# Three of four streams' share transposes as a step ahead of the experts, with order of steps and constants' matmuls redrawn

**Trace summary.** How to read it: one execution, slowest core, us unless ns; L and a number is a source line. 1 busy time by engine, 2 the same in 40 slices (tenths; PEclk the granted TensorE clock), 3 DMA queues, 4 the chain that set the end, 5 groups by cost and what they waited for, 6 DMA issues and landing times.

```text
span 338.7 us, 6870 instructions; the slowest of 8 cores (334.0 to 338.7 us)
## 1 busy us (share of the span) xinstructions
PE 317.1 (94%) x2547; PEld 250.3 (74%) x2547; DVE 215.0 (63%) x625; ACT 185.9 (55%) x392; POOL 97.7 (29%) x225
## 2 busy tenths in 40 slices
PE   5599998998799999999999999999999899999995
PEld 3499996997765454555799978999878486665695
DVE  3747578347888868534666778336877556344685
ACT  2536432335656474888745423262255878889731
POOL 4010016002520232535201135001168753731000
PEclk9879999999999999999999999999999789999999
DMA  7991000000000000000000000000000000000001
GB/s 136 349 309 69 3 0 2 1 2 1 2 0 0 2 3 0 2 0 2 2 1 2 2 0 2 0 2 2 0 2 0 3 0 3 2 1 2 2 15 49
DMA packets 2049, 8.25 MB, mean 24 GB/s; under 512 B 224, under 2 KB 992, under 8 KB 1760
## 3 DMA queue, kind: packets, MB, share of 16 engines
q1 hardware_dynamic: 2016, 7.81, 7.6%
HBM read 7.28 MB, written 0.52 MB: 23 GB/s over the span
## 4 chain that ended last, share of the span: by engine, by line
PE 79%; DVE 11%; ACT 4%; issue 3%; POOL 1%; DVEq 0%; ACTq 0%; POOLq 0%
PE psum L556 7%; PE psum L559 6%; PE psum L557 6%; PE psum L935 6%; PE psum L657 5%; PE psum L669 5%; PE psum L927 5%; PE psum L795 5%; PE psum L741 4%; PE psum L779 4%; PE psum L544 3%; PE psum L910 3%; PE psum L536 3%; DVE big_r L1589 3%; PE psum L696 3%
## 5 line engine op out<-in xcount | busy, mean ns | idle before, releaser
L1240 POOL TENSOR_TENSOR rstd<-var_eps,minus_half 128x2 f32<-128x2 f32 (+1 forms) x24 | 18.2, 762 | 113.7 <-DVE var_eps L1363 113.6
L1589 DVE TENSOR_REDUCE big_r<-psum 128x4 fp32r<-128x1024 f32 x32 | 38.0, 1222 | 11.9 <-PE psum L748 11.7
L935 PE MATMUL psum<-ones_r 128*128 128x512 f32 x99 | 37.3, 455 | 4.9 <-POOL expert_no L1233 3.9
L556 PE MATMUL psum<-big_r,rW_halves 128*128 128x256 f32 x128 | 37.8, 296 | 2.2 <-issue 2.2
L559 PE MATMUL psum<-big_r,rW_halves 128*128 128x256 f32 x128 | 36.8, 288 | 0.0
L557 PE MATMUL psum<-big_r,rW_halves 128*128 128x256 f32 x128 | 36.8, 288 | 0.0
L556 PEld LDWEIGHTS psum<-big_r,rW_halves 128*128 128x128 f32 x128 | 25.2, 197 | 2.8 <-issue 2.8
L557 PEld LDWEIGHTS psum<-big_r,rW_halves 128*128 128x128 f32 x128 | 25.2, 197 | 0.0
L559 PEld LDWEIGHTS psum<-big_r,rW_halves 128*128 128x128 f32 x128 | 25.2, 197 | 0.0
L935 PEld LDWEIGHTS psum<-ones_r 128*128 128x128 f32 x99 | 18.3, 202 | 9.2 <-POOL expert_no L1233 3.9
L1382 DVE TENSOR_SCALAR xn<-x,mean_var,rstd 128x128 f32<-128x128 f32 x48 | 18.6, 486 | 9.9 <-POOL rstd L1240 9.9
(11 more groups left out here) (218 smaller groups left out, 832.3 us busy)
## 6 DMA issues: line engine op xcount, KB each, us to landing
w_expert<-w_expert_dram SPq DMA_DIRECT2D x2, 2048.0 KB, 19.9
kT<-w_router_dram SPq DMA_DIRECT2D x2, 512.0 KB, 10.4
qT<-w_quantised_dram SPq DMA_DIRECT2D x1, 576.0 KB, 22.3
w_dense<-w_dense_dram SPq DMA_DIRECT2D x1, 544.0 KB, 22.4
out_dram<-x SPq DMA_DIRECT2D x4, 128.0 KB, 1.7
x<-x_dram SPq DMA_DIRECT2D x1, 384.0 KB, 6.2
kT<-w_router_dram SPq DMA_DIRECT2D x1, 256.0 KB, 3.6
x<-x_dram SPq DMA_DIRECT2D x1, 128.0 KB, 2.7
```

The source lines that it names most:

```text
L556: pe.matmul(o, weights[0], high, start=start, stop=False)
L935: pe.matmul(out, ones_r[:, :], ones_r[:, None, :].to_broadcast([P, PSF // P, P]), start=True, stop=True, skip_group_check=True)
L1240: pool.tensor_tensor(rstd[s][:, 0:rows, :], var_eps[s][:, 0:rows, :], minus_half[:, 0:rows, :], ALU.pow) \
L1589: dve.tensor_reduce(qs[s][:, t, 4 * m:4 * m + 4, USED:USED + 1], cols("row_max", s, n, 0, 0, 2 * PSF).rearrange("p (g k) -> p g k", g=KV), ...
```

**Old kernel.**

| what | value |
|---|---|
| time, median of 3 executions | 339.3 us (338.53 to 351.26) |
| profiled execution: time, span of its slowest core (0) | 340.51 us, 338.7 us |
| spans of the 8 cores | 334.0 to 338.7 us |
| TensorE (PE) busy on core 0 | 317.1 us, 94% of the span |
| VectorE (DVE), ScalarE (ACT), GpSimd (POOL) busy | 63%, 55%, 29% |
| share of PE in the chain that ended last | 79% |
| constants' matmuls (L935) | 99, 37.3 us of busy time |

**Task.**

```python
def _L0_ffn_ref(x, rW1, rb1, rW2, rb2, rW3, rb3, eW1, eb1, eW2, eb2):
    ...
    capacity = int(T / E * CAPACITY_FACTOR)                 # 256 / 8 * 1.25 = 40
    h = jax.nn.relu(x @ rW1 + rb1)                          # 128 -> 512
    h = jax.nn.relu(h @ rW2 + rb2)                          # 512 -> 512
    scales = jax.nn.softmax(h @ rW3 + rb3, axis=-1)         # 8 experts
    topk_scales, topk_experts = jax.lax.top_k(scales, k)    # k = 2
    ...
    dispatched = dispatched.at[e_flat, b_idx, pos_c].set(jnp.where(keep[..., None], x_rep, 0.0), mode='drop')
    hh = jax.nn.relu(jnp.einsum('ebnc,ech->ebnh', dispatched, eW1) + eb1[:, None, None, :])
    eout = jnp.einsum('ebnh,ehc->ebnc', hh, eW2) + eb2[:, None, None, :]
    gathered = eout[e_flat, b_idx, pos_c]
    gathered = jnp.where(keep[..., None], gathered, 0.0).reshape(B, T, k, C)
    return jnp.sum(topk_scales[..., None] * gathered, axis=2)
...
x = x + 0.5 * _L0_ffn_ref(_layernorm(x), ...)               # stretch 0, experts 0
x = x + _L0_attn_ref(_layernorm(x), ...)                    # 16 query heads, 4 key heads, softmax
x = x + 0.5 * _L0_ffn_ref(_layernorm(x), ...)               # stretch 1 to experts 1
x = x + 0.5 * _L1_ffn_ref(_layernorm(x), ...)               # gated, 384 hidden
x = x + _L1_attn_ref(_layernorm(x), ...)                    # "resonance": tanh instead of softmax
x = x + 0.5 * _L1_ffn_ref(_layernorm(x), ...)
```

**Modification.**

`share_t` becomes a step of a stream's own list, between `share_of` and the experts, for all streams but one: `LATE` keeps stream 3 behind the first experts and stream 2 behind the second. The three strings of `MERGE` are new, and so are the numbers of `EXTRA` (99 constants' matmuls before; 113 after, besides the 6 of `AT_START`, which was 0). By stretch the numbers of `EXTRA` go from 21, 27 and 51 to 28, 30 and 55. No instruction's shape changes, and the transposes are as many as before.

```diff
@@ -77,7 +77,7 @@
 
 
 MOE = ["stats", "norm", "norm_t", "router1", "router2", "logits", "logits_sum", "choose", "prefix", "weigh", "dispatch", "share_of",
-       "experts", "slots", "combine"]
+       "share_t", "experts", "slots", "combine"]
 WINDOW = ["stats", "norm", "norm_t", "qkv", "stack_t"] + ["row_max"] * 8 + ["stack_t"] \
     + ["window"] * (UNITS + 1) + ["context_t", "heads_t", "project"]
 GATED = ["stats", "norm", "norm_t", "gate_up", "down"]
@@ -90,28 +90,31 @@
 
 
 MERGE = (
-    ("0040303444312200002310233312212230203221332200111310011331211132"),
-    ("404200322021110240231031320000310310030110202011011011003130031313312330112321332112233120322310"
-     "2210003311220132230231032313000231122321132013002331120311203232321122332200322"),
-    ("101101303101011010030311203313101223112113113003120021032200202032000313223310223230321001133322"
-     "323320320232122320321212"),
+    ("0040303442432003210013201330012222320322130321211001312121133113201"),
+    ("044200322012110240312013320030001031003111010101301301200331213101210133301122323231323120322103"
+     "2200013311220132230132033210320022132131132103112330021300121132320032322332012232"),
+    ("101130103101011012003031103313101223111321113003210200322010022032003013223301232321113330322310"
+     "223222303032122321320202"),
 )
 
-AT_START = 0
-EXTRA = {("norm_t", 0, 0): 7, ("router1", 0, 0): 1, ("norm_t", 3, 0): 6, ("logits_sum", 2, 0): 1,
-         ("prefix", 1, 0): 2, ("prefix", 3, 0): 2, ("dispatch", 3, 0): 2, ("experts", 0, 0): 1,
-         ("slots", 2, 0): 3, ("combine", 0, 0): 1, ("qkv", 2, 0): 1, ("stack_t", 0, 0): 3,
-         ("norm_t", 1, 1): 1, ("row_max", 0, 0): 1, ("row_max", 0, 1): 1, ("stack_t", 1, 0): 3,
-         ("heads_t", 0, 0): 1, ("project", 0, 0): 1, ("context_t", 1, 0): 1, ("project", 1, 0): 1,
-         ("heads_t", 3, 0): 1, ("norm_t", 1, 2): 1, ("prefix", 3, 1): 1, ("dispatch", 3, 1): 3,
-         ("dispatch", 2, 1): 2, ("experts", 0, 1): 1, ("slots", 1, 1): 1, ("slots", 0, 1): 2,
-         ("gate_up", 1, 0): 4, ("norm_t", 0, 3): 2, ("gate_up", 0, 0): 2, ("combine", 3, 1): 5,
-         ("slots", 2, 1): 1, ("norm_t2", 1, 0): 3, ("qkv1", 1, 0): 3, ("norm_t2", 0, 0): 3,
-         ("norm_t", 3, 3): 3, ("gate_up", 3, 0): 3, ("split1", 1, 0): 1, ("down", 3, 0): 2,
-         ("resonance", 1, 2): 2, ("norm_t", 2, 3): 1, ("split1", 0, 0): 1, ("qkv1", 3, 0): 1,
-         ("resonance", 1, 5): 1, ("resonance", 0, 1): 1, ("resonance", 0, 2): 2, ("resonance", 1, 7): 1,
-         ("gate_t", 3, 0): 1, ("resonance", 3, 0): 1, ("gate_t", 2, 0): 1, ("gate_up", 0, 1): 1,
-         ("project1", 2, 0): 1}
+LATE = ((3,), (2,), ())
+
+AT_START = 6
+EXTRA = {("norm_t", 0, 0): 7, ("router1", 0, 0): 3, ("norm_t", 3, 0): 8, ("router2", 0, 0): 2,
+         ("logits_sum", 1, 0): 1, ("dispatch", 2, 0): 1, ("prefix", 1, 0): 3, ("dispatch", 3, 0): 2,
+         ("share_t", 1, 0): 1, ("slots", 2, 0): 3, ("combine", 0, 0): 1, ("combine", 1, 0): 3,
+         ("norm_t", 1, 1): 2, ("stack_t", 2, 0): 2, ("norm_t", 3, 1): 1, ("stack_t", 1, 0): 1,
+         ("row_max", 0, 7): 1, ("row_max", 3, 4): 1, ("window", 2, 1): 2, ("heads_t", 1, 0): 2,
+         ("heads_t", 3, 0): 1, ("logits_sum", 2, 1): 2, ("dispatch", 3, 1): 4, ("prefix", 2, 1): 3,
+         ("share_t", 1, 1): 1, ("combine", 1, 1): 1, ("slots", 3, 1): 1, ("norm_t", 0, 3): 1,
+         ("down", 1, 0): 1, ("down", 0, 0): 1, ("norm_t2", 1, 0): 3, ("slots", 2, 1): 2,
+         ("norm_t2", 0, 0): 2, ("norm_t", 3, 3): 3, ("gate_up", 3, 0): 2, ("down", 3, 0): 2,
+         ("split1", 1, 0): 2, ("qkv1", 0, 0): 1, ("stack1_t", 1, 0): 1, ("resonance", 1, 2): 3,
+         ("resonance", 1, 4): 2, ("norm_t2", 3, 0): 1, ("split1", 0, 0): 4, ("norm_t", 2, 3): 1,
+         ("qkv1", 3, 0): 2, ("stack1_t", 0, 0): 1, ("gate_t", 0, 0): 1, ("resonance", 0, 1): 2,
+         ("resonance", 0, 3): 2, ("norm_t2", 2, 0): 2, ("stack1_t", 3, 0): 1, ("gate_t", 3, 0): 1,
+         ("resonance", 3, 1): 2, ("stack1_t", 2, 0): 2, ("project1", 1, 0): 1, ("norm_t", 3, 4): 2,
+         ("gate_up", 3, 1): 2}
 
 ON_TENSOR = {"norm_t", "router1", "router2", "logits", "logits_sum", "prefix", "dispatch", "experts", "share_t", "slots",
              "combine", "qkv", "stack_t", "row_max", "context_t", "heads_t", "project", "gate_up", "down", "norm_t2",
@@ -158,15 +161,16 @@
     for k, steps in enumerate(stretches):
         if k:
             out.append(("experts", 0, k - 1))
-            out += [("share_t", s, k - 1) for s in range(STREAMS)]
-        sequences = [steps] * STREAMS + [PREPARE[k]]
+            out += [("share_t", s, k - 1) for s in LATE[k - 1]]
+        sequences = [[step for step in steps if step != "share_t" or s not in LATE[k]] for s in range(STREAMS)]
+        sequences.append(PREPARE[k])
         at = [0] * len(sequences)
         for turn in MERGE[k]:
             s = int(turn)
             step = sequences[s][at[s]]
             at[s] += 1
             s = s % STREAMS
-            n = seen.get((step, s), 0)
+            n = k if step == "share_t" else seen.get((step, s), 0)
             seen[(step, s)] = n + 1
             out.append((step, s, n))
         assert at == [len(one) for one in sequences], at
```

**Estimate beforehand.** TensorE, busy 94% of the span, was taken to set the end. 339.3 - 2.2 (transposes) + 1.5 (constants' matmuls) - 2 (clock) = 336.6, with shorter idle stretches 335.8 us, range 331.5 to 340.5.

**Outcome.** Slower: a run takes 1.1% more time than it did.

The changed kernel took 343.86 us (median), the kernel before 339.3 us. The ratio is 1.0114 with a 95% interval of 1.0089 to 1.0138: the change makes the kernel slower by 1.1%. Ratios here compare only the executions in which neither die (cores 0 to 3, 4 to 7) as a whole ran at a lower clock, so they differ a little from the quotient of two medians.

What follows compares the result with a forecast made beforehand.

Steps and rivals of the forecast that it cites:

- The price of the constants' matmuls: Of 14 added behind the start, perhaps half lie where TensorE would have worked, about 0.25 us each: some +1.5 us.
- The second dip left as it is: Core 0's second clock dip, near slice 32, was left as it is, with no term in the sum.
- The moved transposes: Three streams' share transposes go ahead of the experts, where TensorE's idle time hides part: net about -1.1 us, twice, -2.2 us.
- strongest way to the other side: Moved transposes wait for GpSimd's shares, experts start 2 us later twice, the clock dips as before: 342 us; no own chance.
- The start: Earlier, denser constants' matmuls keep the high clock from 16 to 24 us in most executions: -2 us on the slowest core.
- The last 0.8 us of the forecast: Some gain from shorter idle stretches behind the experts, taking the forecast from 336.6 to 335.8 us.
- The new order as neutral: The rest of the new order of steps was taken as neutral, plus or minus 2 us.

**Why the prediction was wrong.**

**The main cause.** The change puts 33 constants' matmuls, where there were 15, into the resonance sublayer and the gated one behind it; the 18 more all lie in the resonance, where TensorE was full already: in the kernel before it was idle 2.2 us in 59.8 there. With these alone put back to 15, the changed kernel took 339.53 us instead of 343.86, its ratio to the kernel before going from 1.0114 to 0.9977. Part of their cost is plain work: two parts of the third stretch at the full clock, from the first `stack1_t` to the last down step, took 77.4 us with them and 75.2 without. The 18 added 3.8 us of busy time, and 1.3 us of idle time took up some of it. Another part comes on cores whose clock falls to half for 6.8 us, from about 264 us on, and the slowest core is usually one of those. Such a dip cost these parts 2.8 to 3.1 us in the changed kernel, 1.8 in the kernel before, and 1.9 with the 33 put back to 15. At half clock a matmul takes twice its time (0.43 us from one constants' matmul to the next inside the dip, 0.23 outside), and around the dip TensorE of the changed kernel was busy 11.2 of 12 us, that of the kernel before 10.4. The plain work and the dearer dip together are 3.2 us (80.3 against 77.1 us for the two parts, on cores with such a dip) of a loss of some 4.6; where the rest lies isn't shown. Nor is it shown how much is their number and how much their new places, as the runs changed both at once.

**Where the 1.1% is, piece by piece.** The changed kernel with the third stretch of before stands at 0.9963. Giving it the change's order there, with the old constants' matmuls, brings 1.0026. Taking the change's fewer ones in the earlier part of that stretch (22 instead of 36) brings 0.9977: there too each costs something, since with the same order of steps the way from the slots to the first down step shrinks from 10.9 to 10.1 us. The 33 from the first `stack1_t` on bring 1.0114. The two middle steps are 0.6 and 0.5% between ratios whose intervals reach 0.2% to each side; the last is 1.4%.

**The price of the constants' matmuls.** This step failed. The prediction counted how many there are in all, 14 more behind the start, took half of them as hidden, and charged 1.5 us (seven at its 0.25 us are 1.75). The total hid that 18 had been added in one full stretch and 10 in the first two, while 14 went away from the earlier part of the third. They had to be priced by place, and the trace of the kernel before would have allowed it: 18 at 0.23 us are 4.1 us, more than the 2.2 us of idle time there. The 18 cost 1.4% of the time, some 4.6 us.

**The second dip left as it is.** This step failed too. The prediction left the dip near slice 32 at its old cost. Its length didn't change on the slowest cores of the two profiled executions (6.8 us), its cost did, by 1.0 to 1.3 us. The added matmuls may have made it rarer: in the profiled executions of three kernels with these 33 matmuls 11 of 24 cores had it, of the five others 34 of 40. But the time is that of the slowest of eight cores, and a dip on one is enough. Whether they were put there for that isn't shown.

**The moved transposes.** The prediction forecast that moving the transposes saves 1.1 us twice: 0.71 us of idle time and 0.39 us of a constants' matmul ahead of the experts were to take up part of the moved work. This doesn't show at the first experts. On core 1, at the full clock in both kernels, the first slots step began at 73.76 us, before at 73.70: the experts part is 1.8 us shorter, and what stands ahead of it, the moved transposes among it, is 1.8 us longer. The 0.71 us were used; but the constants' matmul stayed, there are 7 more of them ahead of these experts besides the 6 at the start, and TensorE's wait for VectorE ahead of the last dispatch grew from 0.43 to 1.20 us. By the second slots step core 1 was 1.4 us ahead (223.7 to 222.3), but 1.1 of that had come between the first slots and the first `row_max` (90.5 to 89.4), a way that has none of the moved transposes in it. So no run shows the 1.1 us as the transposes' own. With the transposes alone moved, and all else as before, the kernel took 343.39 us, ratio 1.0113: TensorE waited 2.7 and 1.2 us for GpSimd's shares, and the clock fell to half behind the first of these waits on five cores. The prediction had named this wait as its strongest way to the other side; in the whole change it was avoided, and the loss came by another.

**The start.** The prediction counted 2 us for the clock at the start. In the profiled execution of the changed kernel no core was at half clock between 12 and 20 us, where four had been before. But of the 40 cores in the profiled executions of the five kernels with the new start 13 had such a dip, against 16 of 24 with the old one. And 6 of the 40 had a new dip, of 3.4 us from 53.4 to 53.8 us on, each right behind the 1.20 us wait for VectorE. At the second experts the slowest core was only 0.3 us ahead. The gain was sized at the best case of one execution. All of the first two stretches and the start together were worth 0.4%, some 1.3 us. The last 0.8 us of the forecast, from 336.6 to 335.8 for shorter idle stretches behind the experts, had no measured row behind them.

**The new order as neutral.** The order of the third stretch was taken at plus or minus 2 us. With the old constants' matmuls it measured about 0.6% (0.9963 to 1.0026), some 2 us slower, at that bound; together with the change's own 22 early ones 0.14% (0.9963 to 0.9977), within the noise. What in the order costs isn't settled. One part is known: seven of the eight cores waited 1.6 us for one VectorE result at 244 us, where the kernel before waited 0.8, and on one of the seven a dip of 3.4 us began right behind that wait. The held-up VectorE operation behind it was there before the change as well; what is new is how long TensorE waits for it. With part of GpSimd's clearing moved to an earlier step the wait was 0.7 us on all eight cores, and the kernel took 342.44 us, ratio 1.0082 (1.0054 to 1.0111), which doesn't set it apart from the whole change.

**What to carry to other kernels.**

Matmuls put in to keep the clock up are free only inside a wait: price each by the idle time at its place, not by their sum, and look at full stretches first. A step moved forward to fill a gap needs its inputs moved forward as well; ask which engine makes them, how long one takes and in what order. In a kernel timed by its slowest core, something that makes a dip rarer on a core but not absent need not help, while its cost is paid on all.

**What the runs showed of the hardware.**

- **One VectorE operation of 0.34 us took 2.15 us while GpSimd worked.** This was so on all eight cores of the kernel before and on seven of the changed one. The 128x128 `tensor_scalar` on fp32 in SBUF (the core's on-chip memory) ended only when GpSimd had added and cleared for 2.3 us; on core 1 of the changed kernel it ended right behind the addition, before most of the clearing, and took 0.76 us. That is 1.4 of the 2.1 us between core 1 (334.4 us) and core 5 (336.5) at the same full clock. The Trainium skill, page "SBUF — State Buffer", section "Who interferes with whom", says that VectorE in a two-port mode, which a `tensor_scalar` can run in, and GpSimd lock a port pair for a whole instruction and the other is fully blocked; the trace agrees, with 2.15 against 0.34 us, and with 1.26 us once the longest clearing was elsewhere.
- **The first matmuls ran at the lower clock, though the view prints 1.00 for them.** Of the 13 constants' matmuls that open the changed kernel on core 6, those up to 5.7 us come 0.43 us apart or more, the next ones 0.23 us. The trace has no record of the granted clock before 5.7 us on this core, and a stretch without a record is printed as 1.00. The Trainium skill, page "TensorE: Matmul & The Clock Gate", section "Wait — 56ns, not 53.3ns?", gives 426.7 ns from start to start for 512 columns at 1.2 GHz and 215.7 ns at 2.4 GHz; the trace agrees with the first (0.426 us) and comes near the second (0.23). The six more at the start fill 2.9 us in which TensorE would have waited for GpSimd's constants.
- **A clock dip isn't a property of a program alone.** The same kernel showed it on other cores in other executions: the mean clock of core 6 of the changed kernel was 0.984 in one and 1.000 in the next. Where a dip came in the resonance, it began between 260.7 and 272.5 us, in TensorE's first waits there for ScalarE (0.8 to 1.3 us, then 0.3) or up to 1.3 us behind them. The dips of 3.4 us near 53, 60 and 247 us began up to 1.3 us behind a single wait of TensorE as well: 1.87 us for GpSimd near 60, 1.20 us near 53 and 1.6 us near 247 for VectorE.
